# Expert tiles written out instead of looped, 39 instead of 40, with the tail rows and tile tables moved up in the order of the last group

### What is the reference?

```python
xf = x.reshape(-1, C)                      # 4096 tokens, C = 128
shared = geglu(xf, w1s, w2s, w3s)          # gelu(x @ w1) * (x @ w2) @ w3, inner width 512
logits = xf @ Wg
idx = jnp.argmax(logits, axis=-1)          # one of 8 experts for each token
for e in range(N_EXPERTS):
    y = geglu(xf, W1[e], W2[e], W3[e])
    final = final + jnp.where((idx == e)[:, None], y, 0.0)
return (shared + final).reshape(B, T, C)
```

### Which lines change?

The loops over tiles are written out for all engines, and the number of tiles falls from NT + NE = 40 to (4096 + 8 x 127) // 128 = 39. TensorE reads the next tile's expert number in each step, behind the first up-product. GpSimd fills the empty rows ahead of the last group's scatters. In the last group VectorE makes the slots ahead of shared product 0, the tail indices behind step 13, and the tables behind step 14, ahead of the last base sum.

```diff
-TILES = NT + NE
+TILES = (B * S + NE * (P - 1)) // P
...
-            with eng.Fori(0, TILES // U - 1) as i:
-                for r in range(U):
-                    step(after(i, r), (i, r), after(*after(i, r)))
-            last = TILES // U - 1
-            for r in range(U - 1):
-                step((last, r + 1), (last, r), (last, r + 2) if r + 2 < U else None)
+        def turns(step):
+            for k in range(1, TILES):
+                step(k, k - 1, k + 1 if k < LAST else None)
...
             c_scatter(G - 2)
-            c_scatter(G - 1)
             pool.wait_ge(s["nsum_done"], G * NS)
             pool.memset(blank, 0.0).then_inc(s["pool_setup"], 1)
...
+            c_scatter(G - 1)
             pool.wait_ge(s["tail_idx"], 1)
...
-            def e_step(tile, before, behind):
-                first = before is None or before[1] == 0
-                e_before = None if before is None else expert_of(*before) if first else held["before"]
-                e = expert_of(*tile) if first else held["tile"]
+            def e_step(k, before, behind):
                 if behind is not None:
-                    e_transpose(*behind)
-                pe.wait_ge(s["ext"], U * tile[0] + tile[1] + 1)
-                e_up(*tile, e_w1, UP1, "up1_ps", "gelu_done", e)
-                if before is not None and before[1] + 2 <= U and behind is not None:
-                    held["tile"] = expert_of(*behind)
-                held["before"] = e
+                    e_transpose(behind)
+                pe.wait_ge(s["ext"], k + 1)
+                e_up(k, e_w1, UP1, "up1_ps", "gelu_done", expert[k])
+                if behind is not None:
+                    expert[behind] = expert_of(behind)
                 if before is not None:
-                    e_prod_t(*before)
-                e_up(*tile, e_w2, UP2, "up2_ps", "prod_done", e)
+                    e_prod_t(before)
+                e_up(k, e_w2, UP2, "up2_ps", "prod_done", expert[k])
                 if before is not None:
-                    e_down(*before, e_before)
+                    e_down(before, expert[before])
...
                 elif n in (13, 14):
+                    if n == 13 and not has_scan:
+                        c(c_slots)
                     c(c_expert_product, 2 * (n - 13))
...
-                    c(c_expert_product, 1), c(c_slots), a(a_u, qa)
+                    c(c_expert_product, 1)
+                    if has_scan:
+                        c(c_slots)
+                    a(a_u, qa)
...
             for n in range(NS):
                 steps(n, G, 0, False, False, True)
+                if n == 13:
+                    link(dve.tensor_scalar(tail_f[:, :], base[:, :], pid[:, :], None, ALU.add))
+                    dve.tensor_copy(tail[:, :], tail_f[:, :]).then_inc(s["tail_idx"], 1)
+                elif n == 14:
+                    tables()
```

More of the change, by code:

```diff
@@ L271, in groups @@
                 body(g, g % 2, g < G - 1, g > 0)
[L273 to L279, removed]
-            with eng.Fori(0, TILES // U - 1) as i:
-                for r in range(U):
-                    step(after(i, r), (i, r), after(*after(i, r)))
-            last = TILES // U - 1
-            for r in range(U - 1):
-                step((last, r + 1), (last, r), (last, r + 2) if r + 2 < U else None)
+        LAST = TILES - 1
+        def turns(step):
+            for k in range(1, TILES):
+                step(k, k - 1, k + 1 if k < LAST else None)
         def wait_bc(eng, g, n):
@@ L382, in _, with load_tile @@
             sp.wait_ge(s["zeros_out"], 16)
[L384 to L395, removed]
+            def load_tile(k):
+                row = sp.value_load(row_tab[0:1, k:k + 1], min_val=0, max_val=SPARE + (NE - 1) * P)
+                positive(sp, s["xt_read"], k - U + 1)
+                positive(sp, s["numbered"], k - U + 1)
+                sp.dma_start(xt[:, k % U, :], xs_rows[bass.ds(row, P), :]).then_inc(s[f"xt_in{k % U}"], 16)
+            for k in range(TILES):
+                load_tile(k)
             for r in range(2):
-                sp.wait_ge(s[f"ys_out{r}"], 16 * (TILES // 2))
+                sp.wait_ge(s[f"ys_out{r}"], 16 * ((TILES + 1 - r) // 2))
             sp.wait_ge(s["base_ready"], G)
@@ L491, in _, with store @@
                                         in_=blank[:, e, :], in_offset=None).then_inc(s["tails_out"], 16)
-            def store(i, r):
-                stored, made = now(pool, 16 * (U // 2 * i + r // 2)), now(pool, U * i + r + 1)
-                b = r % 2
+            def store(k):
+                b = k % 2
                 apart(pool)
-                positive(pool, s[f"ys_out{b}"], stored)
-                pool.wait_ge(s["numbered"], made)
-                pool.tensor_copy(row_idx[:, b:b + 1], number[:, bass.ds(U * i + r, 1)]).then_inc(s["row_idx"], 1)
+                positive(pool, s[f"ys_out{b}"], 16 * (k // 2))
+                pool.wait_ge(s["numbered"], k + 1)
+                pool.tensor_copy(row_idx[:, b:b + 1], number[:, k:k + 1]).then_inc(s["row_idx"], 1)
                 apart(pool)
-                pool.wait_ge(s["row_idx"], made)
-                pool.wait_ge(s["yo"], made)
+                pool.wait_ge(s["row_idx"], k + 1)
+                pool.wait_ge(s["yo"], k + 1)
                 pool.indirect_dma_start(out=ys_rows, out_offset=bass.IndirectOffsetOnAxis(ap=row_idx[:, b:b + 1], axis=0),
                                         in_=yo[:, b, :], in_offset=None).then_inc(s[f"ys_out{b}"], 16)
[L507 to L511, removed]
+            for k in range(TILES):
+                store(k)
         @block.tensor
@@ L762, in _, with e_transpose @@
             UP1, UP2 = bank[3:5], bank[5:7]
[L764 to L771, removed]
+            def e_transpose(k):
+                pe.wait_ge(s[f"xt_in{k % U}"], 16 * (k // U) + 16)
+                positive(pe, s["ext"], k)
+                pe.transpose(XT_B[:, 0:P], xt[:, k % U, 0:D], ident[:, :]).then_inc(s["xt_read"], 1)
@@ L772, in e_up, with e_prod_t @@
+            def e_up(k, w, banks, done, freed, e):
+                positive(pe, s[freed], k - 1)
+                mm(banks[k % 2][:, :], ext[:, k % 2, :], w[:, bass.ds(e, 1), :].rearrange("p o f -> p (o f)"),
                    start=True, stop=True).then_inc(s[done], 1)
-            def e_prod_t(i, r):
-                pe.wait_ge(s["prod_done"], U * i + r + 1)
-                positive(pe, s["prodt"], U * i + r)
+            def e_prod_t(k):
+                pe.wait_ge(s["prod_done"], k + 1)
+                positive(pe, s["prodt"], k)
@@ L777, in e_prod_t, with e_down @@
                 for f in range(FC):
-                    last = pe.transpose(PT_B[:, f * P:(f + 1) * P], pe_[:, r % 2, f * P:(f + 1) * P], ident[:, :])
+                    last = pe.transpose(PT_B[:, f * P:(f + 1) * P], pe_[:, k % 2, f * P:(f + 1) * P], ident[:, :])
                 last.then_inc(s["prodt_ps"], 1)
-            def e_down(i, r, e):
-                pe.wait_ge(s["prodt"], U * i + r + 1)
-                positive(pe, s["yo"], U * i + r)
+            def e_down(k, e):
+                pe.wait_ge(s["prodt"], k + 1)
+                positive(pe, s["yo"], k)
@@ L784, in e_down @@
                 for f in range(FC):
-                    last = mm(DOWN_B[:, 0:D], pet[:, r % 2, f * P:(f + 1) * P],
+                    last = mm(DOWN_B[:, 0:D], pet[:, k % 2, f * P:(f + 1) * P],
                               e_w3[:, bass.ds(e, 1), f, :].rearrange("p o d -> p (o d)"), start=(f == 0), stop=(f == FC - 1))
                 last.then_inc(s["down_ps"], 1)
-            def expert_of(i, r):
-                return pe.value_load(exp_tab[0:1, bass.ds(U * i + r, 1)], min_val=0, max_val=NE - 1)
@@ L794, in _, with expert_of @@
-            held = {}
-            def e_step(tile, before, behind):
-                first = before is None or before[1] == 0
-                e_before = None if before is None else expert_of(*before) if first else held["before"]
-                e = expert_of(*tile) if first else held["tile"]
-                if behind is not None:
-                    e_transpose(*behind)
-                pe.wait_ge(s["ext"], U * tile[0] + tile[1] + 1)
-                e_up(*tile, e_w1, UP1, "up1_ps", "gelu_done", e)
-                if before is not None and before[1] + 2 <= U and behind is not None:
-                    held["tile"] = expert_of(*behind)
-                held["before"] = e
+            def expert_of(k):
+                return pe.value_load(exp_tab[0:1, k:k + 1], min_val=0, max_val=NE - 1)
@@ L807, in e_step @@
+            expert = {}
+            def e_step(k, before, behind):
+                if behind is not None:
+                    e_transpose(behind)
[3 more added lines that the diff above has]
+                    expert[behind] = expert_of(behind)
                 if before is not None:
-                    e_prod_t(*before)
-                e_up(*tile, e_w2, UP2, "up2_ps", "prod_done", e)
```

(94 more changed lines are left out.)

### What did one profiled run look like?

How to read it: one execution, slowest core, us unless ns; L and a number is a source line. 1 busy time by engine, 2 the same in 40 slices (tenths; PEclk the granted TensorE clock), 3 DMA queues, 4 the chain that set the end, 5 groups by cost and what they waited for, 6 DMA issues and landing times.

```text
span 939.5 us, 9660 instructions
## 1 busy us (share of the span) xinstructions
PE 745.1 (79%) x2503; PEld 377.2 (40%) x2504; DVE 715.1 (76%) x895; ACT 477.0 (51%) x851; POOL 403.6 (43%) x275
## 2 busy tenths in 40 slices
PE   4647679788977977998897889788775748989891
PEld 2423234443434443443444434343332425555550
DVE  4399999899999989989998899899936324444445
ACT  4565657647665674776477376654432212222220
POOL 2044554447446544744654475367430232232321
PEclk9569889799999989998898999899997769999996
DMA  8233553324424343542533343344562011111106
GB/s 215 66 111 104 132 127 85 108 89 132 112 82 133 107 114 91 136 114 80 135 99 106 87 132 107 89 135 128 158 204 103 15 45 34 34 34 34 34 23 187
DMA packets 69942, 95.34 MB, mean 101 GB/s; under 512 B 7104, under 2 KB 30992, under 8 KB 69904
## 3 DMA queue, kind: packets, MB, share of 16 engines
q1 hardware_dynamic: 67344, 89.63, 35.3%
q0 software_dynamic: 2560, 5.27, 1.6%
HBM read 84.63 MB, written 10.25 MB: 101 GB/s over the span
## 4 chain that ended last, share of the span: by engine, by line
PE 56%; DVE 23%; ACT 9%; issue 7%; DMA 2%; POOL 1%; SPq 1%; DVEq 0%; POOLq 0%; ACTq 0%
PE bank L604 12%; PE bank L683 11%; DVE hs L1299 9%; PE bank L771 8%; DVE bx L1290 6%; PE bank L785 5%; PE bank L563 3%; PE bank L619 3%; ACT da L986 2%; PE bx L778 2%; PE bank L571 2%; ACT tmp_c L849 1%; PE bank L593 1%; PE bank L669 1%; SPq L298 1%
## 5 line engine op out<-in xcount | busy, mean ns | idle before, releaser
L458 POOL TENSOR_TENSOR hc<-hs,bcs 128x1024 f32<-128x1024 f32 x128 | 301.1, 2352 | 343.3 <-DVE bx L1290 330.1
L1299 DVE TENSOR_TENSOR_SCAN hs<-da,bx 128x1024 f32<-128x1024 f32 x128 | 292.4, 2284 | 3.0
L683 PE MATMUL bank<-hc,ident 128*128 128x512 f32 x512 | 245.9, 612 | 34.3 <-POOL hc L458 34.2
L986 ACT ACTIVATE da<-dt,neg_a 128x510 f32<-128x510 f32 x256 | 163.6, 707 | 7.3 <-DVE dt L1194 3.6
L683 PEld LDWEIGHTS bank<-hc,ident 128*128 128x128 f32 x512 | 96.6, 196 | 164.5 <-issue 109.7
L1290 DVE TENSOR_TENSOR bx<-keep,bcs 128x1024 f32<-128x1024 f32 x128 | 157.3, 1229 | 5.3
L504 POOL DMA_INDIRECT ys_rows<-hs,row_idx x40 | 39.0, 975 | 110.7 <-ACT number L1066 85.6
L943 ACT ACTIVATE act_c<-bank 128x512 f32<-128x512 f32 x64 | 38.1, 596 | 91.6 <-PE bank L604 91.4
L1404 DVE COPY da<-bx 128x512 f32<-128x512 f32 x40 | 27.7, 692 | 56.7 <-PE bx L778 56.6
L1065 ACT ACTIVATE hs<-bx 128x128 f32<-128x128 f32 x40 | 11.1, 278 | 111.4 <-PE bx L767 111.4
L468 POOL DMA_INDIRECT xs_rows<-h_tok,slot x32 | 41.5, 1298 | 51.9 <-DVE slot L1265 46.1
(11 more groups left out here) (209 smaller groups left out, 1017.1 us busy)
## 6 DMA issues: line engine op xcount, KB each, us to landing
bcs<-bc_rows SPq DMA_DIRECT2D x128, 512.0 KB, 4.7
a_or_experts<-in_L_ffn_W SPq DMA_DIRECT2D x16, 256.0 KB, 5.9
hs<-xs_rows SPq DMA_DIRECT2D x40, 64.5 KB, 1.8
x_all<-in_L_attn_hidden_states SPq DMA_DIRECT2D x8, 256.0 KB, 5.2
bcs<-in_L_ffn_W SPq DMA_DIRECT2D x8, 256.0 KB, 6.0
keep<-ys_rows SPq DMA_DIRECT2D x8, 256.0 KB, 4.6
out<-x_all SPq DMA_DIRECT2D x8, 256.0 KB, 3.6
sh_rows<-sh_stage SPq DMA_DIRECT2D x7, 256.0 KB, 5.0
```

Source lines behind the costliest of these rows:

```text
L458: pool.tensor_tensor(hc[:, n % RING_P], hs[:, n % RING_H], bcs[:, n % RING_C, 1].unsqueeze(1).broadcast_to([P, H, GT]), ALU.mult)\
L683: last = mm(Y[h][:, :], ident[:, :], hc[:, n % RING_P, h, :], start=False, stop=(n == NS - 1))
L986: last = f(da[:, n % RING_A, h, :, 1:S], dt[:, q, h, :].rearrange("p (b t) -> p b t", b=GB)[:, :, 1:S], ACT.Exp, scale=neg_a[:, h, n:n + 1])
L1299: dve.tensor_tensor_scan(hs[:, n % RING_H].rearrange("p h t -> p (h t)"), da[:, n % RING_A].rearrange("p h b t -> p (h b t)"), bx[:, :], 0 ...
```

### How fast was the old version?

| what | number |
|---|---|
| TensorE busy, 800 to 850 us | 45.73 of 50 us, granted clock 1.00 |
| VectorE, ScalarE, GpSimd busy there | 21.74, 12.55, 14.06 us |
| granted clock, 730 to 760 and 760 to 800 us | 0.73, 0.90 |
| TensorE's transpose of a tile waits, from 740 us on, for nothing shown | 11.9 us, 9 times, longest 1.4 |
| the same for the tile load | 17.4 us, 2 times, longest 16.8 |
| last group's four scatters start | 740.42, 741.68, 742.94, 744.20 us |
| eight tail scatters, first and last start | 749.18, 758.04 us; the last lands 2.32 us after its start |
| tables (VectorE) | 748.31 to 753.08 us |
| shared product 0, 1 of the last group | 734.59, 738.06 us |
| 32 shared matmuls of the last group | 742.76 us, 3.84 us long |
| TensorE's first tile transpose, last tile's down product | 763.42, 918.78 us |

### What did the forecast say?

TensorE's chain of waits was taken to bound the expert stage, GpSimd's scatters the stretch before the first tile. 940.7 - 15.4 - 3.4 - 7.4 = 914.5 us; predicted 914 us, 908 to 920 in 8 of 10 cases.

### What happened to the run time?

The kernel now needs 2.6% less time.

The kernel takes 916.71 us (914.19 to 919.36), against 941.49 us of the kernel before in the same comparison: a ratio of 0.974, 95% interval 0.972 to 0.976, that is 24.8 us less. The span of the profiled execution falls from 939.5 to 915.5 us.

The account below looks back on a forecast made before the run.

Parts of the forecast that it names:

- One tile less: In the expert stage, one tile fewer takes 3.4 us off the kernel.
- Written-out tiles: In TensorE's expert stage, nine gaps go, eight of 1.76 us and the last some 1.3, together 15.4 us.
- The rival: In the expert stage, every written-out tile pays 1.76 us, so the kernel ends at about 967 us; given little chance.
- The last group's order: Ahead of the first tile, slots follow the rank counts, so the first tail scatter starts 7.4 us earlier.
- The microsecond from the clock: Ahead of the first tile, TensorE's shorter idle time may keep its clock up and give back another microsecond.

### Why was the prediction right, and where its steps missed?

The prediction was 914 us, 908 to 920; measured were 916.71. The main cause of the gain is TensorE's expert stage, 19.05 us shorter in the profiled execution (156.53 to 137.48 us from the first tile's transpose to the end of the last down product). One tile less is 3.43 of it; the other 15.6 us are nine stops that are gone, in which TensorE, at the end of a pass of its loop, went back or left it and then read two expert numbers with no matmul queued behind them. The order of the last group gave another 6.3.

**Written-out tiles, forecast 15.4 us: right in size (15.6), and now taken apart.** Every tile now takes 3.43 us. In the loop, eight of the nine stops cost 1.76 us each and the last, on leaving the loop, 1.3. The prediction left open how much was the branch and how much the reads. With no loop, but two expert numbers read at the head of every fourth tile, a stop costs 1.12 us (925.7 us in all). With TensorE in a loop and the reads a step ahead, a return costs 0.39 us (919.27 us). With both it is 1.75 us (931.13 us). So the blocking reads are the larger part, 1.12 of 1.75, the return is 0.39, and 0.24 us show only with both.

Behind the last matmul that it hands out it takes 0.67 us to the next tile's transpose with the return alone, 1.41 with the reads alone and 2.08 with both (medians): these times add up, though the return alone also moves its kept registers and a read in the loop first has its address worked out, some 0.1 us each. Two other things come once with a stop, whatever made it, and so do not add up: matmuls already queued cover the first 0.6 us, and the tile behind a stop takes another 0.24 to 0.29 us. So the 0.24 us are no third cost of the loop; this is read from the traces, and no run isolates it.

The Trainium skill, "DMA: Bandwidth & Descriptors", section "Latency and other measured facts", gives a floor of about 600 ns for tensor_load; two would be an estimated 1.2 us. In these traces the record of one such load on TensorE is 0.30 us long, half of that floor, and the measurement decides; with the register operations behind it a read takes 0.65 us of the sequencer without a loop and 0.76 in it. That two reads cost 1.12 us in all is therefore no confirmation of the floor.

**One tile less, forecast 3.4 us: right.** The loop put back on TensorE alone takes 153.04 us for 39 tiles against 156.53 for the 40 before, 3.49 us apart; a tile by itself is 3.43.

**The rival, that straight-line code or reads cost every tile 1.76 us (967 us): fell.** The tiles hold 3.43 us to the end. Its sum was also wrong: it added 30 tiles to a time from which all nine stops were already taken, and 39 tiles would have given 914.5 + 39 x 1.76 = 983 us. The code does stream in from memory now. The DMA queues over nearly the whole expert stage, before and after (queue, kind: packets, MB, share):

```profile
q1 hardware_dynamic: 5252, 2.41, 6.9%
q0 software_dynamic: 1120, 2.30, 4.8%
```

```profile
q1 hardware_dynamic: 5328, 2.45, 7.6%
q0 software_dynamic: 1152, 2.36, 5.2%
q8 instruction: 6, 0.10, 0.3%
q14 instruction: 5, 0.04, 0.1%
```

In the loop (766 to 906 us) there is no instruction packet at all; written out (759 to 892 us) there are 11, and no tile waits for one. The Trainium skill, "Runtime: NRT & Kernel Launch", section "Instruction fetch mechanics", says that code is prefetched in sequence, mostly hidden, and that a taken branch stalls when its target is outside the window held. The first half agrees with the 11 packets and the unchanged 3.43 us; the stall does not occur in this loop, whose returns fetched nothing, so its gap was not a fetch.

**The last group's order, forecast 7.4 us: right in mechanism, 1.1 us short in the profiled execution after.** The first tail scatter starts 7.21 us behind the rank counts instead of 14.59, a move of 7.38 us. By the trace half of it comes because the slots no longer wait for a shared product, half because the tails follow the scatters without waiting for the base sum. With the old order put back alone the kernel took 922.33 us, and its first tile stood 28.74 us behind the rank counts, against 21.25 to 21.37 in the three runs that kept the new order and changed only TensorE's tile code. In the changed kernel itself it was 22.57, because the last tail took longer to land, a term that the prediction took as unchanged. The DMA queues while the last tail lands, after, and in the run with the loop and its late reads put back on TensorE:

```profile
DMA packets 65, 0.15 MB, mean 41 GB/s; under 512 B 32, under 2 KB 32, under 8 KB 64
...
q0 software_dynamic: 64, 0.13, 11.5%
q8 instruction: 1, 0.02, 1.5%
...
xs_rows<-hc,tail POOLq DMA_INDIRECT x1, 3.6
```

```profile
DMA packets 64, 0.13 MB, mean 58 GB/s; under 512 B 32, under 2 KB 32, under 8 KB 64
...
q0 software_dynamic: 64, 0.13, 17.1%
...
xs_rows<-hc,tail POOLq DMA_INDIRECT x1, 2.3
```

The one trace of six with an instruction packet in that stretch has a landing of 3.61 us; the other five, with none, have 2.28 to 2.32. In the four runs that vary the change a packet fell among the earlier tails instead. The tail scatter issued 0.5 to 0.6 us ahead of that packet took 2.58 to 2.90 us to land; the ones before and behind, in flight with the same packet, took 2.27 to 2.39. None of these was the last tail, so the first tile did not move. That the packet delayed the last landing is likely, then, but no other tail lost 1.3 us, and no run isolates it: the cause stays open.

**The microsecond from the clock did not come.** The prediction thought that a shorter idle time might keep TensorE's clock up. The granted clock in the idle stretch and over the first tile, before and after (stretch; busy times of the engines; granted clock, DMA share, GB/s):

```profile
747.00:763.00 16.00, 0.00 (x0) 0.00 (x0) 5.60 (x18) 0.00 (x0) 7.68 (x8) 0.62 0.12 37
763.00:769.00 6.00, 5.03 (x9) 2.02 (x9) 0.65 (x1) 2.99 (x8) 0.19 (x1) 0.58 0.22 55
```

```profile
749.00:757.80 8.80, 0.00 (x0) 0.00 (x0) 2.23 (x7) 0.00 (x0) 2.67 (x3) 0.66 0.13 39
757.80:763.00 5.20, 4.45 (x9) 1.99 (x9) 0.36 (x1) 2.94 (x8) 0.19 (x1) 0.59 0.24 60
```

The idle time was halved, and the first tile still ran at 0.59, near the lower of the two levels (1.2 of 2.4 GHz).

The rest of the 2.2 us between the forecast 914.5 and the measured 916.71 is small, by the profiled executions: the last stretch, from the last down product to the end, took 20.17 us after and 19.55 before, the rank counts stood 0.69 us later, and the expert stage gained 0.25 us more than forecast (19.05 against 15.4 + 3.4). No run shows that the change made the first two.

### What carries over to other kernels?

Before writing a loop out, see what its first step waits for: here the register reads at the head of a pass cost about three times what the return did, and reading a step ahead, kept in a register across the return, saved 931.13 - 919.27 = 11.9 us with the loop kept. What counts is the sequencer's time beyond the matmuls already queued, here 0.6 us of them. A chain of scatters at the end of a phase is shortened by what releases its first one; an index that needs only counts should not stand behind products that need matmuls.

### What did the runs show that was not expected?

The return of a TensorE loop costs 0.39 us when nothing blocks at its head, and two late reads cost 1.12 us, yet together they cost 1.75: the sequencer's times add up, but the matmuls already queued hide the first 0.6 us of a stop only once. A register load on TensorE is recorded with 0.30 us, and less than half of a read, 0.65 us, is the load itself. Written-out code brings instruction packets into the DMA engines, and the one that fell into the landing of the last tail scatter went with 1.3 us more on the path that sets the end, in an otherwise idle stretch; that it caused them is likely, not shown.
